# PSUM banks divided anew in an attention stage: four for scores, two for the scores of the maximum

### Which function is being tuned?

```python
scores = jnp.einsum('bhqd,bhkd->bhqk', q, k) / math.sqrt(HEAD_DIM)   # 8 heads of 16
log_adj = jnp.log(adjacency + 1e-06)
scores = scores + log_adj[:, None, :, :]
attn = jax.nn.softmax(scores, axis=-1)
out = jnp.einsum('bhqk,bhkd->bhqd', attn, v)
x = x + out.transpose(0, 2, 1, 3).reshape(b, n, HIDDEN) @ Wo.T + bo
x = x + ffn(_layernorm(x))          # top 2 of 8 experts: the router's part runs in the same windows
```

### Which lines change?

The scores get two pairs of banks, used in turn, and the scores for the maximum one pair. VectorE takes the maximum of each head in an instruction of its own. TensorE may fill the pair for the maximum once every maximum of the slots before is done. The logarithms of the masks are computed in slots 4 and 5 in place of 8 and 10, their split in slot 6 in place of 12, and the placing of v moves from slot 5 to 8. GpSimd adds the adjacency's small constant in slot 5 in place of 12, and only to the two tiles that its own products read; VectorE adds it inside its two products. The conversion of the row numbers to integers goes from VectorE to ScalarE.

```diff
-    ST = [m.psum[:, 0, :], m.psum[:, 1, :]]
-    SM = [m.psum[:, 2:4, :], m.psum[:, 4:6, :]]
+    ST = [m.psum[:, 0:2, :], m.psum[:, 2:4, :]]
+    SM = m.psum[:, 4:6, :]
...
-    PICK_AT = ((11, 0), (11, 1), (12, 0))
+    PICK_AT = ((11, 0), (11, 1))
...
-                if maxima and s == 12:
-                    wait_alone(pool, m, log_whole, b + 2)
-                    pool.tensor_scalar(adj[:, v, 1:, :], adj[:, v, 1:, :], ADJ_EPS, 1.0,
+                if maxima and s == 5:
+                    wait_alone(pool, m, adj_loaded[v], 16 * nv + 16)
+                    pool.tensor_scalar(adj[:, v, 1::2, :], adj[:, v, 1::2, :], ADJ_EPS, 1.0,
                                        ALU.add, ALU.mult).then_inc(adj_ready, 1)
...
+        def row_numbers(c, cu):
+            act.wait_ge(posf_ready, c + 1)
+            act.copy(pos2[:, cu, :, :], posf[:, :, :]).then_inc(pos_ready, 1)
...
-                        act.activation(ex[:, s % RING, h, :], ST[h], ACT.Exp, scale=DH ** -0.5
+                        act.activation(ex[:, s % RING, h, :], ST[s % 2][:, h, :], ACT.Exp, scale=DH ** -0.5
...
-                if s == 5 and maxima:
+                if s == 8 and maxima:
                     place_v(b + 1, 1 - u)
-                if s in (8, 10) and maxima:
-                    log_mask(b + 1, n + u, 1 - u, (s - 8) // 2)
+                if s in (4, 5) and maxima:
+                    log_mask(b + 1, n + u, 1 - u, s - 4)
...
+                if s == 12 and route:
+                    row_numbers(b - 2, u)
...
-            if k == 2:
-                dve.wait_ge(posf_ready, c + 1)
-                dve.tensor_copy(pos2[:, cu, :, :], posf[:, :, :]).then_inc(pos_ready, 1)
...
-                        dve.tensor_reduce(mx[:, 2 * (1 - u) + g, col:col + HALF + 1:HALF],
-                                          SM[s % 2], AX.X,
-                                          ALU.max, negate=True).then_inc(max_done, 1)
+                        for h in (0, 1):
+                            at = col + HALF * h
+                            dve.tensor_reduce(mx[:, 2 * (1 - u) + g, at:at + 1], SM[:, h, :],
+                                              AX.X, ALU.max, negate=True).then_inc(max_done, 1)
...
-                            dve.wait_ge(adj_ready, b + 1)
-                        dve.wait_ge(exp_ready, EXPS * b + 2 * s + 2)
-                        dve.tensor_tensor(ex[:, s % RING, :, :], ex[:, s % RING, :, :],
-                                          adj[:, u, s % HALF // 2, :].unsqueeze(1).to_broadcast(
-                                              [P, 2, NODES]), ALU.mult).then_inc(made_dve, 1)
+                            wait_alone(dve, m, adj_loaded[u], 16 * n + 16)
+                        wait_alone(dve, m, exp_ready, EXPS * b + 2 * s + 2)
+                        dve.scalar_tensor_tensor(
+                            ex[:, s % RING, :, :],
+                            adj[:, u, s % HALF // 2, :].unsqueeze(1).to_broadcast([P, 2, NODES]),
+                            ADJ_EPS, ex[:, s % RING, :, :], ALU.add, ALU.mult).then_inc(made_dve, 1)
...
-                    if maxima and (s, half) == (12, 1):
+                    if maxima and (s, half) == (6, 1):
                         split_log(b + 1, 1 - u)
...
-                pe.wait_ge(max_done, SLOTS * bb + HALF * g + HALF)
+                pe.wait_ge(max_done, EXPS * bb + SLOTS * (g + 1))
...
-                            wait_pos(pe, exp_ready, EXPS * b + 2 * s + h - 1)
+                            wait_pos(pe, exp_ready, EXPS * b + 2 * s + h - 3)
                             for part in (0, 1):
-                                pe.matmul(ST[h], ident4[:, :], mask[:, u, part, kt // 2, :],
+                                pe.matmul(ST[s % 2][:, h, :], ident4[:, :], mask[:, u, part, kt // 2, :],
                                           start=(part == 0), stop=False)
...
-                            wait_pos(pe, exp_ready, EXPS * b + 2 * s + h - 1)
-                        pe.matmul(ST[h], ks[row:row + ROWS + SHIFTS, buf, pair,
-                                            kt * P:(kt + 1) * P],
+                            wait_pos(pe, exp_ready, EXPS * b + 2 * s + h - 3)
+                        pe.matmul(ST[s % 2][:, h, :],
+                                  ks[row:row + ROWS + SHIFTS, buf, pair, kt * P:(kt + 1) * P],
...
-                    wait_pos(pe, max_done, SLOTS * (b + 1) + s - 1)
+                    wait_pos(pe, max_done, EXPS * (b + 1) + 2 * s)
                     for h in (0, 1):
                         row = ODD * h
-                        last = pe.matmul(SM[s % 2][:, h, :],
+                        last = pe.matmul(SM[:, h, :],
```

### What does the profiler show before the change?

One profiled execution on the slowest core, in us unless ns is written; L12 is line 12 of the kernel. 1 busy time (PEld: TensorE's weight loads), 2 busy tenths in 40 slices (PEclk: granted clock), 3 DMA queues, 4 the chain that ended last, 5 costly groups with the idle time before them and its releaser, 6 DMA issues. The chain is left out here.

```text
span 1089.9 us, 21724 instructions
## 1 busy us (share of the span) xinstructions
PE 921.8 (85%) x5634; PEld 569.0 (52%) x5634; DVE 852.9 (78%) x1807; ACT 560.3 (51%) x1165; POOL 694.3 (64%) x479
## 2 busy tenths in 40 slices
PE   5877999899999999999999999824999999999900
PEld 3543344344434344434444343324999999999800
DVE  7968668888888888889788886454898989899844
ACT  6542647575676667666756756512333333333334
POOL 4530646497787788778777877861555555555534
PEclk9985979898899889889988988856999999999955
DMA  5985122143314232322323120025777777777467
GB/s 184 332 282 181 36 93 69 35 113 90 102 48 112 78 78 81 106 83 62 100 84 106 45 84 14 18 79 170 213 223 218 216 218 217 220 219 218 140 211 258
DMA packets 76740, 148.13 MB, mean 136 GB/s; under 512 B 17312, under 2 KB 38560, under 8 KB 74656
## 3 DMA queue, kind: packets, MB, share of 16 engines
q1 hardware_dynamic: 68000, 129.73, 40.5%
q0 software_dynamic: 8704, 17.97, 4.6%
HBM read 106.99 MB, written 40.13 MB: 135 GB/s over the span
## 5 line engine op out<-in xcount | busy, mean ns | idle before, releaser
L690 POOL TENSOR_TENSOR weights<-weights,adj_T 128x1024 f32<-128x1024 f32 x128 | 316.8, 2499 | 134.5 <-ACT weights L792 133.9
L792 ACT ACTIVATE weights<-psum 128x512 f32<-128x512 f32 x512 | 277.6, 594 | 212.4 <-PE psum L1054 210.5
L957 DVE TENSOR_REDUCE minus_max<-psum 128x2 f32<-128x1024 f32 x256 | 307.8, 1218 | 80.5 <-PE psum L1068 78.3
L1235 POOL DMA_INDIRECT outs_by_choice<-block_out,row_of_result x144 | 158.4, 1100 | 140.2 <-issue 62.3
L1351 PE MATMUL psum<-block_T_parts,w_parts 128*128 128x256 f32 x1296 | 175.7, 290 | 2.9 <-DVE block_T_parts L1262 2.9
L1054 PE MATMUL psum<-q_stack,k_stack 50*128 50x512 f32 x512 | 158.6, 523 | 20.7 <-ACT weights L792 20.7
L1351 PEld LDWEIGHTS psum<-block_T_parts,w_parts 128*128 128x128 f32 x1296 | 160.7, 192 | 11.8 <-DVE block_T_parts L1262 6.5
L700 POOL DMA_INDIRECT rows_by_expert<-xn,row_index x128 | 137.0, 1071 | 37.0 <-issue 33.5
L1014 PE MATMUL psum<-weights,v_pad 128*32 128x512 f32 x1024 | 150.8, 664 | 6.7 <-POOL weights L690 6.5
L1068 PE MATMUL psum<-k_stack,q_stack 48*128 48x512 f32 x512 | 129.9, 464 | 20.7 <-DVE minus_max L957 19.9
L1054 PEld LDWEIGHTS psum<-q_stack,k_stack 50*128 50x128 f32 x512 | 61.0, 192 | 165.2 <-ACT weights L792 118.2
(11 more groups left out here) (143 smaller groups left out, 1097.2 us busy)
## 6 DMA issues: line engine op xcount, KB each, us to landing
qk_parts_dram<-weights SPq DMA_DIRECT2D x16, 1024.0 KB, 5.0
adj_T<-adjT SPq DMA_DIRECT2D x16, 1024.0 KB, 5.4
w_block<-w SPq DMA_DIRECT2D x36, 384.0 KB, 3.2
weights<-w SPq DMA_DIRECT2D x72, 192.0 KB, 2.6
weights<-w SPq DMA_DIRECT2D x36, 384.0 KB, 3.4
q_stack<-qk_parts_dram SPq DMA_DIRECT2D x192, 64.0 KB, 2.3
k_stack<-qk_parts_dram SPq DMA_DIRECT2D x192, 64.0 KB, 2.3
block_rows<-rows_by_expert SPq DMA_DIRECT2D x72, 130.0 KB
```

The lines of the kernel that those rows point to most:

```text
L690: pool.tensor_tensor(ex[:, s % RING, :, :], ex[:, s % RING, :, :], adj[:, u, s % HALF // 2, :].unsqueeze(1).to_broadcast([P, 2, NODES]), A ...
L792: act.activation(ex[:, s % RING, h, :], ST[h], ACT.Exp, scale=DH ** -0.5).then_inc(exp_ready, 1)
L957: dve.tensor_reduce(mx[:, 2 * (1 - u) + g, col:col + HALF + 1:HALF], SM[s % 2], AX.X, ALU.max, negate=True).then_inc(max_done, 1)
L1235: pool.indirect_dma_start(outs_d[:, :], bass.IndirectOffsetOnAxis(ap=dest[:, q, t:t + 1], axis=0), yr[:, q, t, :], None).then_inc(y_out[q] ...
```

### How fast was the old version?

| what | value |
|---|---|
| median of 3 runs (lowest to highest) | 1083.67 us (1083.59 to 1091.41) |
| profiled execution: time / span | 1091.73 / 1089.9 us |
| busy share of the span: TensorE, VectorE, GpSimd, ScalarE | 85%, 78%, 64%, 51% |
| busy in a stretch of attention, 460 to 500 us: TensorE, VectorE, GpSimd, ScalarE | 37.38, 33.39, 32.43, 26.07 of 40 us |
| granted TensorE clock in that stretch, share of full speed | 0.91 |

### What happened to the run time?

The edit cost 8.9% of the run time.

The changed kernel takes 1182.51 us (median of 4 runs, 1181.84 to 1183.29) against 1084.88 us before: slower, by a ratio of 1.089 with a 95% interval of 1.084 to 1.093. The profiled execution has a span of 1180.2 us (before 1089.9), so the two traces differ by 90.3 us. The profiled execution of the kernel before was one of its slower ones (1091.73 us), so the traces lie closer together than the medians, which are 97.6 us apart.

What follows compares the result with a forecast made beforehand. Bound before by the TensorE-ScalarE hand-off; the change brings VectorE into the loop. 15 windows at 3 to 5 us more add 45 to 75 us, the first some 11, the last gains about 5: 1148 us, range 1105 to 1180.

Steps and rivals of the forecast that it cites:

- The serial chain of fill and maxima: In attention, a fill waits for both maxima before it and they for both fills: at least 1.95 us per plain slot.
- the window of maxima alone: The first window, going from 16 times 1.22 to 16 times 1.95 us, some 11 us more.
- The 0.58 us of the forecast: TensorE's refill of the maximum's banks, taken as long as for scores, from its restart to the next exponentials.
- The window: One graph's 16 attention slots: 40 to 42 us, 3 to 5 more than before, in 15 windows: 45 to 75 us.
- VectorE's other work: Mask split, its two products, expert choice and residual with statistics, no longer hidden, exceed the refill gap by some 5 us.
- The last window, with scores and no maxima: The final attention window, scores alone, gains about 5 us.
- the prediction's credit for the conversion's 1.86 us: Moving the cast off VectorE saves 1.86 us there, already counted in the some 5 us of excess work.

### Why was the prediction right in its direction and too low in its size?

The main cause of the measured 97.6 us is that the scores for the maximum were left with one pair of banks. With the banks put back and everything else of the change kept the kernel took 1064 us in place of 1182; with the bank change alone it took 1180. The prediction named this cause, and its direction was right: it forecast 1148 us, with a range that ended at 1180 us, and 1182.5 us was measured.

- *The serial chain of fill and maxima.* Right. A slot with nothing else between two fills was put at 1.95 us at least. In the window of maxima alone the trace shows 2.18 us: the pair of maxima takes 1.29 us, under the forecast 1.37, and the fill 0.89 us, over the forecast 0.58, because the fill's two matmuls ran there at the lower of TensorE's two clock levels (0.80 us in place of 0.50, at a granted clock of 0.50). So that window lost 14 us and not 11. With each bank handed over by itself the kernel took 1133 us: half of the loss hangs on the two banks being filled and reduced as one, in part by way of the clock, which rose from 0.84 to 0.94. The 0.58 us of the forecast is the time from the end of one pair of exponentials to the start of the next; from TensorE's restart, as the prediction has it, it is 0.54 us (449.52 to 450.06 us of the trace before).
- *The window.* 40 to 42 us was forecast, from about 37; 42.6 from 37.5 us was measured. The forecast was a sum: 16 slots at 1.95 us, or 3.1 us where TensorE has values and masks in between, made 36.5 us, and VectorE's other work 5 us more. (How many slots were taken as long, the prediction does not say; 36.5 us would be four to five.) This is the step that failed, and it failed in one term: TensorE's own work was priced at durations of full clock, and nothing was put down for what new idle time does to the clock. In the trace after, TensorE stands idle for 1.5 to 1.6 us twice a window, while VectorE's maxima wait behind other work, and runs the next 6.5 us at a granted clock of 0.50 to 0.51, the level of 1.2 GHz. The kernel before had one such stretch a window; over 300 to 620 us the granted clock fell from 0.91 to 0.84. With TensorE kept busy by repeated matmuls in the two places, its waits for the maxima were as long in all (38.9 us in 320 against 37.5), the granted clock was 0.98, a window took 39.2 us and the kernel 1127 us. So with the clock held the window lies under the forecast, and the 56 us that carried the time past it are the clock's. They are not all new, since one of the two stretches stood in the kernel before. The page "TensorE: Matmul & The Clock Gate" of the Trainium skill, section "What's actually happening", says that the clock has two states, full and half, and that activity lifts the half; the 1.00 and 0.50 of the trace agree.
- *The last window, with scores and no maxima, was to gain about 5 us from the free score banks.* Wrong. It went from 31.6 to 32.5 us, by the copies of the turned rows at its two ends. Timeline before:

```profile
669.31 0.59 ACT L797 COPY xn_T<-psum 128x512 f32<-128x512 f32 x1
700.87 0.59 ACT L797 COPY xn_T<-psum 128x512 f32<-128x512 f32 x1
```

  Timeline after:

```profile
756.01 0.59 ACT L801 COPY xn_T<-psum 128x512 f32<-128x512 f32 x1
788.55 0.59 ACT L801 COPY xn_T<-psum 128x512 f32<-128x512 f32 x1
```

  The granted clock over this window was 0.99 before and 0.88 after, so the term that was left out acts here too; whether it alone took the gain was not tried. And the changed kernel with its scores in one pair of banks took 1174 us, no more than with two.
- *VectorE's other work, once hidden behind the second buffer, now counts.* Right in kind: the normalising ahead of a maximum waits 1.2 us for a transpose, and the maximum with it, though the prediction did not list this work. But the prediction's credit for the conversion's 1.86 us did not show: all that the change does besides the banks saves 22 us with the old banks and nothing measurable with the new (1180 us without it, 1182.5 us with it). Why it is lost there in full stays open. The 1.86 us was hardly VectorE's own work either: in the full windows before, all but the first, a conversion takes 1.54 to 1.57 us and ends with GpSimd's product beside it, in the last window 4.85 us, and with no product beside it 0.17 us.

How the loss is made up, by these runs: from 1064 us with the old banks to 1127 us with the new ones and TensorE kept busy, at nearly the same granted clock (0.97 and 0.98), 63 us for the chain itself, the repeated matmuls included (some 0.7 us in each of two places a window); from there to 1182.5 us another 56 us for the half-speed stretches. Against the kernel before, the 22 us of the rest go off, of which some may be the clock's too (0.91 before, 0.97 with the old banks and the rest of the change).

### What carries over to other kernels?

A pair of buffers belongs where producer and consumer would otherwise exclude each other, and taking it from one hand-off to give it to another pays only if the one that loses it has slack: compare both cycles, fill plus drain, before moving a bank. If a pair has to be shared, hand over its halves one by one: here that alone took the time from 1182.5 to 1133.2 us. When a change puts a new wait in front of TensorE, look in the trace for what the granted clock does behind it, and price TensorE's work there at the slower level.

### What did the runs show of the hardware?

- An idle time of 1.5 to 1.6 us, after 12 us of uninterrupted work at a granted clock of 1.00, was followed by 6.5 us at 0.50. Some 0.7 us of repeated matmuls in each such place (eight in 1.21 us for two in 0.50 us) kept the granted clock at 0.98 over 320 us and made the kernel 56 us faster.
- A maximum over 512 elements in PSUM takes 0.682 us and one over 1024 takes 1.218 us. Two of 512 in a row overlap and take 1.29 us, so the split costs 0.06 us in the bare cycle (slots of 2.18 and 2.12 us). Doing both heads in one instruction again gave 26 us.
- A conversion of 128x8 numbers to integers took 1.54 to 1.57 us on VectorE beside a product on GpSimd in all full windows but the first, and ended with that product (434.51 and 434.46 us in one); it took 0.17 us with no product beside it, and 0.20 us on ScalarE. That it waits for the product is read from the trace and was not tried.
- The page "PSUM — Partial Sum Buffer" of the Trainium skill, section "PSUM bank collisions raise a hardware error", calls for a guard by bank between engines that share it. No run here shows what happens without one. In the kernel with the hand-over per head each bank has its own guard, in place of one for the pair, and it took 1133.2 us.
